# Graph attention layer: results kept in the place of the tile's own rows, scattered after the last gather

**Trace summary.** The page is one execution under the profiler, slowest core; times in us unless marked ns, Lnnn a source line. Parts: engine busy times, 40 slices in busy tenths (PEclk is TensorE's granted clock), DMA queues, the critical chain, the costliest instruction groups (busy, mean ns, idle before and its releaser), DMA issues.

```text
span 317.7 us, 4181 instructions
## 1 busy us (share of the span) xinstructions
PE 237.2 (75%) x1316; PEld 183.9 (58%) x1319; DVE 224.6 (71%) x625; ACT 165.6 (52%) x286; POOL 189.1 (60%) x203
## 2 busy tenths in 40 slices
PE   6599975850216886998969879968699799676990
PEld 6344431210103575987858769957588698565990
DVE  3589799699824874395866968888789868884111
ACT  1575999820004375676855788745377314532320
POOL 8686621293067666677887887887768686102032
PEclk9789999775555579799999999997999989996998
DMA  5999999999935444645455446456454346000000
GB/s 161 385 395 421 418 398 346 405 299 330 315 99 165 132 128 138 174 112 169 144 153 174 137 134 179 118 161 184 139 181 112 101 149 142 16 19 17 0 28 28
DMA packets 23456, 58.02 MB, mean 183 GB/s; under 512 B 4019, under 2 KB 12485, under 8 KB 21382
## 3 DMA queue, kind: packets, MB, share of 16 engines
q0 software_dynamic: 8368, 27.01, 29.2%
q1 hardware_dynamic: 14228, 29.91, 25.5%
q10 hardware_dynamic: 834, 0.79, 1.0%
HBM read 51.40 MB, written 10.49 MB: 195 GB/s over the span
## 4 chain that ended last, share of the span: by engine, by line
POOL 26%; PE 21%; issue 14%; DVE 14%; DMA 10%; ACT 10%; another core or an unknown queue 2%; SPq 1%; POOLq 0%; ACTq 0%; DVEq 0%
POOL arena L749 15%; PE bank L992 5%; DMA tab_scratch<-in_x_dram 5%; PE bank L853 4%; POOL rstd_late L769 4%; DMA arena<-kv_scratch,places 4%; POOL tab L739 3%; POOL out_dram L775 3%; PE score L983 3%; DVE arena L1683 2%; ACT arena L1188 2%; DVE arena L1689 2%; ACT query L1196 2%; PE bank L961 2%
## 5 line engine op out<-in xcount | busy, mean ns | idle before, releaser
L749 POOL DMA_INDIRECT arena<-kv_scratch,places x79 | 87.0, 1101 | 22.2 <-issue 22.2
L992 PE MATMUL bank<-w_sb,gelu_t 128*128 128x256 f32 x256 | 65.9, 405 | 0.0
L983 PE MATMUL score<-h_t,w_sb 128*128 128x128 f32 x512 | 64.6, 281 | 0.0
L983 PEld LDWEIGHTS score<-h_t,w_sb 128*128 128x128 f32 x512 | 62.6, 199 | 0.6 <-ACT h_t L1314 0.3
L992 PEld LDWEIGHTS bank<-w_sb,gelu_t 128*128 128x128 f32 x256 | 50.2, 203 | 6.7
L769 POOL TENSOR_TENSOR rstd_late<-var_late,minus_half 128x1 f32<-128x1 f32 (+3 forms) x23 | 21.1, 919 | 34.6 <-DVE var_late L1752 23.9
L1260 ACT ACTIVATE gelu_t<-score 128x512 f32<-128x512 f32 x32 | 19.1, 597 | 29.1 <-PE score L983 25.0
L853 PE MATMUL bank<-tab,arena 128*128 128x512 f32 x64 | 31.3, 639 | 0.7 <-DVE arena L1466 0.6
L775 POOL DMA_INDIRECT out_dram<-y_out,places x16 | 18.9, 1179 | 19.8 <-ACT y_out L1306 16.4
L739 POOL DMA_INDIRECT tab<-tab_scratch,places x16 | 17.2, 1075 | 19.3 <-DVE place_value L1611 15.0
L1642 DVE TENSOR_TENSOR arena<-arena,query 128x1024 f32<-128x1024 f32 (+3 forms) x22 | 24.5, 1113 | 3.8 <-DMA arena<-kv_scratch,places 1.8
(11 more groups left out here) (151 smaller groups left out, 450.0 us busy)
## 6 DMA issues: line engine op xcount, KB each, us to landing
arena<-in_adj_dram SPq DMA_DIRECT2D x6, 1024.0 KB, 12.3
w_sb<-in_adj_dram SPq DMA_DIRECT2D x6, 1024.0 KB, 12.9
kv_scratch<-arena SPq DMA_DIRECT2D x8, 512.0 KB, 9.7
tab<-in_x_dram SPq DMA_DIRECT2D x4, 512.0 KB, 11.2
own_t<-in_adj_dram SPq DMA_DIRECT2D x2, 1024.0 KB, 14.6
gelu_t<-in_adj_dram SPq DMA_DIRECT2D x2, 1024.0 KB, 11.5
tab_scratch<-in_L_gnn_h_target_dram SPq DMA_DIRECT2D x1, 2048.0 KB, 11.9
tab_scratch<-in_x_dram SPq DMA_DIRECT2D x1, 2048.0 KB, 16.1
```

The lines of the kernel that those rows point to most:

```text
L749: pool.indirect_dma_start(kv_ring[:, ring_at[m] + j, :], None, kv_dram[:, :], at).then_inc(gathered[m][piece], 16)
L983: mm = pe.matmul(hid_ps[(2 * n + half) % 3][:, f % 4 * P:(f % 4 + 1) * P], w1_sb[:, k, f * P:(f + 1) * P], h2_t[:, n % 2, k, :], start=(k ...
L992: pe.matmul(ff_ps[:, 0:D], gelu_t[:, n % 2, f, :], w2_sb[:, f, :], start=(f == 0), stop=False, skip_group_check=True)
```

**Timings so far.**

| | before |
|---|---|
| time, median of 3 runs | 323.15 us (321.42 to 323.96) |
| the profiled execution's own time | 319.45 us |
| its span | 317.7 us |
| PE busy | 237.2 us (75%) |
| DVE busy | 224.6 us (71%) |
| POOL busy | 189.1 us (60%) |
| ACT busy | 165.6 us (52%) |
| gathers of neighbour rows, L749 | 79, 1101 ns each |
| scatters of results, L775 | 16, 1179 ns each |
| powers, L769 | 23, 919 ns each |

**Reference program.**

```python
hs, ht = layer_norm(x_or_h_source, ln1), layer_norm(h_target, ln1)
q, k, v = ht @ Wq + bq, hs @ Wk + bk, hs @ Wv + bv        # 8 heads of 32
logits = where(adj != 0, q k^T / sqrt(32), -1e30)
ht = ht + (softmax(logits) @ v) @ Wo + bo
ht = layer_norm(ht, ln2)
out = ht + gelu(ht @ W1) @ W2
result = layernorm(x + out)
```

**Change tried.**

`y_stays(n)` holds for tiles 3 to 15: the own rows of these tiles are the last to occupy their slot of `tab`, so the result is written there instead of to `y_out`, and the wait for a free `y_out` buffer is left out. Their scatters are no longer made one a step: none is made until all rows are gathered (step 12). Then one drain comes first, and scatters follow, up to three a step (`SAVES`), and all that are left in the last step. Tiles 0 to 2 are saved as before. The drains of steps 13 to 15 are gone.

```diff
--- before.py
+++ after.py
@@ -67,6 +67,7 @@
     TR = 13
     CR = 3
     YR = 2
+    SAVES = 3
     QR = 6
     OWN_RING = 8
     LEAD = 5
@@ -532,6 +533,13 @@
         def edge_rows(m):
             return kv_ring[:, ring_at[m]:ring_at[m] + SLOTS[ORDER[m]], :]
 
+        def y_stays(n):
+
+            return TILES - TR <= n < TILES
+
+        def y_at(n):
+            return tab[:, n % TR, 0:D] if y_stays(n) else y_out[:, n % YR, :]
+
         def node_of(n):
             if n >= TILES:
                 return node[:, n - TILES:n - TILES + 1]
@@ -773,10 +781,10 @@
                 if n < TILES:
                     at = col_of[ORDER[n]]
                     pool.indirect_dma_start(out[:, :], bass.IndirectOffsetOnAxis(ap=places[:, at:at + 1], axis=0),
-                                            y_out[:, n % YR, :], None).then_inc(y_saved[n % YR], 16)
+                                            y_at(n), None).then_inc(y_saved[n % YR], 16)
                 else:
                     t = n - TILES
-                    pool.dma_start(out[t * P:(t + 1) * P, :], y_out[:, n % YR, :]).then_inc(y_saved[n % YR], 16)
+                    pool.dma_start(out[t * P:(t + 1) * P, :], y_at(n)).then_inc(y_saved[n % YR], 16)
 
             def finish(lo):
                 hi = lo + TILES
@@ -786,6 +794,7 @@
                             rsqrt_group(("lead", j))
                         else:
                             fetch(m, j)
+                saved, drained = lo, False
                 for s in range(lo if lo == 0 else lo - LEAD, hi + 1):
                     step = s - lo
                     if lo == 0:
@@ -799,11 +808,16 @@
                     if lo == 0:
                         for m, j in fetches_of(step)[1]:
                             fetch(m, j)
-                    if s > lo:
-                        save(s - 1)
-                    if lo == 0 and lo < s < hi and ROWS_BY[step] == ROWS_BY[-1]:
+
+                    all_gathered = lo > 0 or ROWS_BY[step] == ROWS_BY[-1]
+                    if lo == 0 and all_gathered and not drained:
 
                         pool.drain()
+                        drained = True
+                    upto = s if all_gathered or not y_stays(s - 1) else 0
+                    for n in range(saved, upto if s == hi else min(upto, saved + SAVES)):
+                        save(n)
+                        saved = n + 1
 
             pool.wait_ge(places_ready, 3)
             pool.wait_ge(v_added, TILES)
@@ -1301,9 +1315,9 @@
             def normalise_y(n):
                 at = column_of["y", n]
                 act.wait_ge(shift_late_ready, group_of["y", n] + 1)
-                if n >= YR:
+                if n >= YR and not y_stays(n):
                     act.wait_ge(y_saved[n % YR], 16 * (n // YR))
-                act.activation(y_out[:, n % YR, :], y_sum[:, n % 2, :], ACT.Identity, bias=shift_late[:, at:at + 1],
+                act.activation(y_at(n), y_sum[:, n % 2, :], ACT.Identity, bias=shift_late[:, at:at + 1],
                                scale=rstd_late[:, at:at + 1]).then_inc(y_ready, 1)
 
             def copy_h2(n):
```

**After the run.** Change in run time: -3.8%.

| | before | after |
|---|---|---|
| time, median of 10 runs each | 321.14 us | 308.67 us |
| ratio to before | | 0.962 (0.956 to 0.968) |
| the profiled execution's own time | 319.45 us | 304.37 us |
| its span | 317.7 us | 302.6 us |

The change makes the kernel faster by 3.8%. The prediction had 316.5 us, with 311.5 to 321 as its range: the direction was right, the gain was twice what was forecast. The median of the ten runs of before is lower than that of the three that were known (323.15 us). Some executions of one kernel take a few per cent longer than the others; medians here are of all runs and ratios of the fast runs alone, so a ratio can differ from the quotient of two medians.

What follows compares the result with a forecast made beforehand. POOL, which issues everything indirect, was taken to hardly rest up to about 267 us, with DVE nearly full too. Gains of 2.5 + 3 + 1 = 6.5 us from 323.15 us gave 316.5 us, 311.5 to 321 in 8 of 10 cases.

Steps and rivals of the forecast that it cites:

- Removing eight scatters from the gather stretch: Scatters 3 to 10 leave the stretch up to about 267 us: 10 to 12 us of POOL, counted as 2.5 us.
- The wait for a free result buffer: ACT no longer waits for a free result buffer; claimed to be off the path, with no gain counted.
- The drain: The single drain begins 7 to 8 us sooner, right behind its step's power, lasting nearly 9 us; counted as 3 us.
- the later drains: Three later drains go; the power at 305.35 had begun 1.0 us after its input, so 1 us more was counted.
- the two gains: Scatters leaving the gather stretch, 2.5 us, and the drains, 3 and 1 us, were added as separate terms.
- The strongest way to the other side: Drain backlog plus three scatters delay the power 4 us, later bursts two more by 1 to 2: about 325 us; slower 0.05.

**Why the gain was twice what was forecast.**

In each step POOL raises the variances to a power on which the normalisation of that step waits; steps are measured here from one such power to the next.

The main cause of the 12.5 us (321.14 to 308.67 us) is that POOL, which works strictly in order, no longer issues eight scatters among the gathers on which the steps wait. With a scatter in each of steps 4 to 11 the time from the power of step 4 to that of step 12 was 96.0, 93.7 and 94.8 us in three kernels; with the scatters deferred it was 89.0, 89.2, 88.0 and 89.3 us in four. That is 5.9 us between the means. In the times of whole kernels the deferral was worth 4.4 us (312.56 against 308.12 us with one scatter a step put back alone). The second cause is nearly as large: the drain, which had stood between a fresh result and the next power. With the drains changed alone the ratio was 0.9845, that is 4.9 us. The two make 9 to 11 us. The rest of the 12.5 us was not traced to the change, and the gain was not the same everywhere: where the kernel before took 314.35 us, the deferral with the old drains took 8.7 us off.

**Removing eight scatters from the gather stretch, taken as 2.5 us: the step that failed.** The prediction put eight scatters at 10 to 12 us of POOL (they were 9.95 us and eight gaps of 0.3 us) and then counted only a small part, because DVE was seen to lose little to late powers or late rows. They were worth 5.9 us in the traces and 4.4 us in whole kernels. A power's lateness against its own input is no measure of what a busy queue costs, because the input is late as well: DVE can only weigh rows whose gathers have landed, and these gathers stand behind the scatters. The chain of work that ended last in the kernel before runs through four of the eight scatters:

```profile
181.67 1.46 POOL out_dram L775
...
196.56 1.01 POOL out_dram L775
...
206.86 2.01 POOL out_dram L775
208.86 0.30 issue
...
211.70 3.62 DMA arena<-kv_scratch,places
215.34 0.96 DVE arena L1642
...
257.69 1.30 POOL out_dram L775
```

With their gaps that is 7.0 us, and it could be read before the change was made. (With the drains changed alone seven of the eight lie on that chain.) The power of step 8 started 0.1 us behind its input in the kernel before and looked harmless, yet the interval that ends with it was 13.5 us, against 11.6 us in the changed kernel.

The account of the queue in the two traces: 12.4 us of scatters and gaps were taken away; 4.4 us turned into idle time of POOL ahead of the powers (6.0 us before, 10.4 us after), about 1 us went to other instructions of POOL that took longer, and 7.0 us came off the time. That the chain also gave 7.0 us is in part chance, for single scatters do not come off one for one. Step 6 to 7 took 15.1 us in every kernel with a scatter or a fill and 13.9 us in every one without: 1.3 us, though the scatter there had 2.01 us and a gap, because the gather that took its turn then lasted 1.95 us and no longer 0.97 us. Nor does idle time tell them apart: the three intervals in which POOL had none ahead of the power became 0.6, 1.3 and 1.4 us shorter, and two with 0.92 and 2.04 us became 2.0 and 1.4 us shorter.

**POOL's time or the transfers.** With the scatters deferred, but a fill of a scratch tile by POOL, 1.45 us, in the place of each, the stretch took 91.9 us and the kernel 307.52 us. So half of the 5.9 us comes back with POOL's time alone, with no transfer; and the fills add 10.6 us to the queue where the scatters had 12.4 us. The 2.9 us that are left (94.8 us with one scatter a step from tab, less 91.9) lie mostly in one interval, that from step 9 to 10, of 8.8 us against 10.4 to 11.5 us. Whether that is the smaller load, the transfers, or the spread between executions (93.7 to 96.0 us for the same instructions in the stretch) was not separated.

**The wait for a free result buffer, taken as off the path: nothing speaks against it.** With results written to tab, one drain, and still a scatter a step, the kernel took 312.56 us, 0.986 of the kernel before; with the two buffers kept and the drains alone changed the ratio was 0.985. The intervals are about 1% wide to either side, so a cost below some 3 us would not show.

**The drain, taken as 3 us for its place and 1 us for the later drains: the sum was close, its parts were not.** As forecast it lasts as long at its new place (8.87 us). With the drains alone changed the interval that holds it fell from 17.4 to 13.9 us, 3.5 us. The later drains cost nothing: the power of step 15 did start 1.0 us late before and 0.1 us late after, but the two intervals behind the power of step 14 take 13.4 us in both kernels. In the kernel before the chain that ended last runs there on PE without a gap, from 288.99 to 310.2 us, and that power is not on it. What the forecast lacked is 0.9 us in the step behind the drain, which goes with the PE clock; with 0.5 us at the very end of the span these parts make the 4.9 us. Ahead of step 13 PE idled while it waited for the late power:

```profile
288.99 0.69 PE L970 MATMUL bank<-ident,h 128*128 128x128 f32 x2 [4.76 <-ACT h L1298]
```

The chain that ended last then has in the kernel before:

```profile
289.68 3.41 PE bank L992 x8
```

and in the kernel after:

```profile
276.83 1.73 PE bank L1006 x8
```

The same eight matmuls take twice as long, at half of the clock (1.2 and not 2.4 GHz), right behind an idle time of 4.76 us on PE; in the kernel after that idle time is 1.83 us. The granted clock of that step was 0.69 before and 1.00 after. The Trainium skill says the same in TensorE: Matmul & The Clock Gate, section "What's actually happening": the gate passes half of the pulses to an array that has been idle and all of them again after sustained work. The trace agrees: later in the kernel before, with PE busy, such a group takes 1.73 us again. Such falls also stand in two intervals of the gather stretch of before (0.87 and 0.86), and in none of after. They are no visible part of the 5.9 us: the interval from step 7 to 8 took 13.5 us at 0.87 and, with the drains alone changed, 13.4 us at a full clock, and that from step 10 to 11 took 11.8 us at 0.86 and, with a scatter a step from tab, 11.8 us at a full clock.

**The prediction treated the two gains as separate; they are not.** The deferral with the drains left where they had been, behind the scatters, took 305.61 us, 0.971 of the kernel before. It has all of the gain: intervals of 88.0, 14.0 and 22.9 us against 89.2, 13.3 and 23.2 us with the one drain ahead. A drain behind three old results begins 5.6 us after the power of its step, against 0.7 us with the drain ahead of them and 8.5 us before, and so it ends about when the next input is there (the power is 0.6 us late). It had been late because POOL waited 6.42 us for the result of the scatter before it. So the deferral by itself already holds what the new place of the drain gives; with the results deferred, the runs show no further gain from the drain's place.

**The strongest way to the other side** was a drain whose backlog, with the three scatters behind it, delays the power of step 13 by 4 us. It did not come: the power starts 0.1 us behind its input, and the bursts of three scatters in steps 13 to 15 (4 us each) end before the next input is there (POOL idles 3.97, 1.68 and 2.78 us ahead of these powers).

**The level.** The prediction subtracted from 323.15 us, the median of three runs. The median of ten is 321.14 us. With 5.9 and 5 us that gives 310.2 us, some 1.5 us above what was measured.

**What to carry to other kernels.**

For an engine that works in order, do not judge what a piece of work costs by how late single instructions are against their inputs, for the inputs may be late from the same queue. Look which of these pieces lie on the chain that ended last, and add up their rows and gaps: here four of eight scatters, 7.0 us, against the 2.5 us that the lateness suggested. That is an estimate of the whole and not of each piece. Work that nothing waits for belongs behind the last work that something waits for, if its data can stay where they are; a buffer that has just become dead is such a place. And where a fixed cost such as a drain must be paid, put it where the engine waits anyway, and not behind a wait for a result that has just been made. Look, too, whether a late instruction is on the chain at all: the power that was 1.0 us late near the end was not, and to have it in time gave nothing.

**What the runs showed that was not expected.**

The deferral without any drain was slower by 6.2 us than the deferral with the old drains (311.77 against 305.61 us), though a drain stands for 8.9 us of POOL's time and no power came later without it. The time from the last power to the end of the span grew from 6.2 to 12.4 us. The reading that fits, an argument and not shown by a row, is that something is outstanding after the indirect DMAs and has to be waited for once: in a drain in the middle the wait overlaps with the other engines, and without one it stands at the end, where nothing overlaps. It is not the landing of the gathers: in the changed kernel the last one was issued at 256.20 and DVE began on its rows at 261.08, while the drain ended at 269.4. What it is no row shows.

A POOL row of an indirect DMA is not the transfer: that last gather took POOL 1.94 us, and its rows were used 4.9 us after its start. The Trainium skill has this in Perfetto Trace Analysis, section "DMA Instruction — SWDGE (GPSIMD)": the profiled end is when the last descriptor is written, not when the data have moved. The trace agrees.
